# An attention batch with three banks for maxima and its side work in two shared banks

### Which function is being tuned?

```python
qkv = (x @ w_qkv).reshape(Bx, Tx, 3, H, HD)
q, k, v = ...
scores = jnp.einsum('bhqd,bhkd->bhqk', q, k) * SCALE
scores = jnp.where(causal[None, None], scores, -jnp.inf)
q_proj = jnp.einsum('bhtd,hd->bht', q[..., :8], head_dirs)
k_proj = jnp.einsum('bhtd,hd->bht', k[..., :8], head_dirs)
scores = scores + head_scales[None, :, None, None] * (q_proj[..., :, None] * k_proj[..., None, :])
attn = jax.nn.softmax(scores, axis=-1)
out = jnp.einsum('bhqk,bhkd->bhqd', attn, v)
return out_transposed_to_tokens @ w_out
...
h = _layernorm(x, axis=-1) * (1 + ca) + sa
x = x + ga * _L1_attn_ref(h, ...)
```

### What does the change do?

A third bank takes maxima, so each of a head's three fills has its own. The products with values and the turned maxima, which had a bank to themselves, go into the side banks, and a second tile takes their copies. The query and key products go one to a head instead of two, the value product is cut in two halves (heads 5 and 11), and the other side work moves to other heads, on all engines. VectorE negates the maxima behind the second fill instead of the third. Queries and keys are stored by halves of the heads, and the first group's load waits for the first half alone.

```diff
-        MAX0, SIDE_A, PV_BANK, SIDE_B = 3, 5, 6, 7
+        MAX0, SIDE_A, MAX2, SIDE_B = 3, 5, 6, 7
+        PV_BANK = (SIDE_A, SIDE_A, SIDE_A, SIDE_B)
+        TOP_BANK = (SIDE_A, SIDE_B, SIDE_A, SIDE_A)
+        O_BANK = SIDE_B
+        OUT_BANK, DELTA_BANK = (SIDE_B, SIDE_A), (SIDE_A, SIDE_B)
...
+        MAX_BANK, MAX_DONE = (MAX0, MAX0 + 1, MAX2), (1, 3, 4)
...
-            n = 3 * h + f
-
-            if n >= 2:
-                pe.wait_ge(*mxr(b, 4 * ((n - 2) // 3) + (1, 3, 4)[(n - 2) % 3]))
+            if h:
+                pe.wait_ge(*mxr(b, 4 * (h - 1) + MAX_DONE[f]))
             elif not (isinstance(b, int) and b == 0):
-                pe.wait_ge(*mxr(b - 1, 4 * HEADS - 1 + n))
+                pe.wait_ge(*mxr(b - 1, 4 * (HEADS - 1) + MAX_DONE[f]))
             for qt, col in MAX_TILES[f]:
                 w = (qt + 1) * P
-                out = bank(MAX0 + n % 2)[:, col:col + w]
+                out = bank(MAX_BANK[f])[:, col:col + w]
...
                 pe.wait_ge(*vs(b, 1))
-                if not (isinstance(b, int) and b == 0):
-                    pe.wait_ge(*oe(b - 1, NG))
-            else:
-                pe.wait_ge(*oe(b, g))
             for kt in range(TT):
                 for hh in range(GROUP):
                     w = T - kt * P
-                    last = pe.matmul(bank(PV_BANK)[32 * hh:32 * hh + 32, kt * P:T], values[:, kt, GROUP * g + hh, :],
+                    last = pe.matmul(bank(PV_BANK[g])[32 * hh:32 * hh + 32, kt * P:T], values[:, kt, GROUP * g + hh, :],
...
             for h in range(HEADS):
+                g = h // GROUP
+                after = (i, g + 1) if g + 1 < NG else (i + 1, 0)
                 for f in range(3):
                     if f == 2 and h % GROUP == 0 and not (first and h == 0):
-                        pe.wait_ge(*neg(i, N_SHIFT * (h // GROUP + 1)))
-                        pe_pv(pe, *((i, h // GROUP - 1) if h else (i - 1, NG - 1)))
+                        pe_pv_bank_free(pe, i, h, first, last)
+                        pe_pv(pe, *((i, g - 1) if h else (i - 1, NG - 1)))
                     pe_scores(pe, i, h, f, first)
                     if h + AHEAD < HEADS:
                         pe_max(pe, i, h + AHEAD, f)
                     elif not last:
                         pe_max(pe, i + 1, h + AHEAD - HEADS, f)
-                    if f == 1 and h % GROUP == 1 and not (last and h + GROUP > HEADS):
-
-                        g = h // GROUP
-                        if g:
+                    if f == 1 and h % GROUP == 1 and not (last and g == NG - 1):
+                        if h > 1:
                             pe.wait_ge(*oe(i, g))
                         else:
-                            pe.wait_ge(*(neg(i, N_SHIFT) if first else oe(i - 1, NG)))
-                        pe_turn_max(pe, *((i, g + 1) if g + 1 < NG else (i + 1, 0)))
-                if h in (0, 1) and not last:
-                    for n in (2 * h, 2 * h + 1):
-                        if n == 0:
-                            pe.wait_ge(*hTl(i + 1, DK))
-                        elif n >= 2:
-                            pe.wait_ge(*qr(i + 1, n - 1))
-                        pe_qk(pe, n)
-                if h == 3 and not last:
-                    pe.wait_ge(*qr(i + 1, 4))
-                    pe_values(pe, i + 1)
-                if h == 4 and not first:
-                    if not last:
-                        pe.wait_ge(*ve(i + 1, 2))
-                    pe_turn_o(pe, i - 1, 3, SIDE_B)
+                            pe.wait_ge(*(hTf(i + 1, DK) if first else oe(i - 1, NG)))
+                        pe_turn_max(pe, *after)
+                if h == 0 and not last:
+                    pe.wait_ge(*hTl(i + 1, DK))
+                    if first:
+                        pe.wait_ge(*neg(i, N_SHIFT))
+                    pe_qk(pe, 0)
+                if h == 1 and not last:
+                    pe.wait_ge(*neg(i, 2 * N_SHIFT))
+                    pe_qk(pe, 1)
+                if h in (2, 3) and not last:
+                    pe.wait_ge(*qr(i + 1, h - 1))
+                    pe_qk(pe, h)
+                if h == 5 and not last:
+                    pe.wait_ge(*neg(i, 3 * N_SHIFT))
+                    pe_values(pe, i + 1, (0,))
                 if h == 5 and not first:
+                    pe.wait_ge(*(neg(i, 2 * N_SHIFT) if last else qr(i + 1, 4)))
+                    pe_turn_o(pe, i - 1, 3)
+                if h == 6 and not first:
+                    pe.wait_ge(*(neg(i, 3 * N_SHIFT) if last else ve(i + 1, 1)))
                     for f in range(DK):
                         pe_turn_tok(pe, i - 1, f)
-                if h == 7:
-                    pe.wait_ge(*(ve(i + 1, 2) if first else yl(i - 1, 2)))
-                    pe_turn_o(pe, i, 0, SIDE_B)
-                if h == 8 and not first:
+                if h == 8:
+                    pe.wait_ge(*(qr(i + 1, 4) if first else yl(i - 1, 2)))
+                    pe_turn_o(pe, i, 0)
+                if h == 9 and not first:
+                    pe.wait_ge(*on(i, 1))
                     pe_out(pe, i - 1, 0)
-                if h == 9:
+                if h == 10:
                     if not first:
-                        pe.wait_ge(*on(i, 1))
+                        pe.wait_ge(*neg(i, 4 * N_SHIFT))
                         pe_out(pe, i - 1, 1)
-                if h == 10:
-                    pe.wait_ge(*(ve(i + 1, 2) if first else dl(i - 1, 1)))
-                    pe_turn_o(pe, i, 1, SIDE_A)
+                    pe.wait_ge(*(on(i, 1) if first else dl(i - 1, 1)))
+                    pe_turn_o(pe, i, 1)
+                if h == 11:
                     if not first:
                         pe_turn_delta(pe, i - 1, 0)
+                    if not last:
+                        pe.wait_ge(*on(i, 2))
+                        pe_values(pe, i + 1, (1,))
                 if h == 12 and not first:
-                    pe.wait_ge(*xs(i - 1, 1))
+                    pe.wait_ge(*(on(i, 2) if last else ve(i + 1, 2)))
                     pe_turn_delta(pe, i - 1, 1)
                 if h == 13:
-                    pe.wait_ge(*on(i, 2))
-                    pe_turn_o(pe, i, 2, SIDE_A)
+                    pe.wait_ge(*(ve(i + 1, 2) if first else xs(i - 1, 2)))
+                    pe_turn_o(pe, i, 2)
                     if turn:
-                        pe.wait_ge(*(on(i, 1) if first else xs(i - 1, 2)))
-                        pe_turn_ln(pe, i + 2, 1)
+                        pe.wait_ge(*neg(i + 1, N_SHIFT))
+                        pe_turn_ln(pe, i + 2, 1, SIDE_A)
                 if h == 14 and turn:
-                    pe.wait_ge(*on(i, 3))
-                    pe_turn_ln(pe, i + 2, 0)
+                    pe.wait_ge(*hTf(i + 2, 1))
+                    pe_turn_ln(pe, i + 2, 0, SIDE_A)
+
+        def pe_pv_bank_free(pe, i, h, first, last):
+            if h == 0:
+                pe.wait_ge(*on(i - 1, 3))
+            elif h == GROUP:
+                pe.wait_ge(*(neg(i, N_SHIFT) if last else qr(i + 1, 3)))
+            elif h == 2 * GROUP:
+                pe.wait_ge(*(ve(i + 1, 1) if first else yl(i - 1, 1)))
+            else:
+                pe.wait_ge(*(neg(i, 4 * N_SHIFT) if first else xs(i - 1, 1)))
...
-                    if f == 2 and h % GROUP == 1 and not (last and h + GROUP > HEADS):
+                    if f == 1 and h % GROUP == 1 and not (last and h + GROUP > HEADS):
...
         def act_keep_oT(act, b, g):
             act.wait_ge(*pv(b, g + 1))
-            if not (isinstance(b, int) and b == 0 and g == 0):
-                act.wait_ge(*(otp(b, g) if g else otp(b - 1, NG)))
-            act.activation(oT[:, :], bank(PV_BANK), ACT.Copy).then_inc(oe.sem, 1)
+            if g >= 2:
+                act.wait_ge(*otp(b, g - 1))
+            elif not (isinstance(b, int) and b == 0):
+                act.wait_ge(*otp(b - 1, NG - 1 + g))
+            act.activation(oT[g % 2], bank(PV_BANK[g]), ACT.Copy).then_inc(oe.sem, 1)
...
+                    if (h, f) == (1, 0) and not last:
+                        act_qk(act, i + 1, 0)
+                    if h in (2, 3, 4) and not last:
                         if f == 0:
-                            act_qk2(act, i + 1, 1)
-                        act_qk(act, i + 1, 2 + f)
-                    if h == 3 and f < 2 and not last:
-                        act_qk2(act, i + 1, 2 + f)
-                    if h == 4 and f < 2 and not last:
-                        act_values(act, i + 1, (f,))
-                    if h == 6 and f < 2 and not first:
+                            act_qk2(act, i + 1, h - 2)
+                        if f == 1:
+                            act_qk(act, i + 1, h - 1)
+                    if (h, f) == (5, 0) and not last:
+                        act_qk2(act, i + 1, 3)
+                    if (h, f) == (6, 0) and not last:
+                        act_values(act, i + 1, (0,))
+                    if h == 7 and f < 2 and not first:
```

(59 more changed lines are left out.)

### Where does the old version spend its time?

One profiled execution on the slowest core, in us unless ns is written; L12 is line 12 of the kernel. 1 busy time (PEld: TensorE's weight loads), 2 busy tenths in 40 slices (PEclk: granted clock), 3 DMA queues, 4 the chain that ended last, 5 costly groups with the idle time before them and its releaser, 6 DMA issues. The chain is left out here.

```text
span 2681.3 us, 45165 instructions
## 1 busy us (share of the span) xinstructions
PE 2320.9 (87%) x15010; PEld 1680.5 (63%) x15010; DVE 1624.2 (61%) x3570; ACT 1314.3 (49%) x2260; POOL 435.1 (16%) x364
## 2 busy tenths in 40 slices
PE   7999999998799996588888888888888875169997
PEld 6666667666688884455555555555555565158996
DVE  4666767675444546656666666665666555766664
ACT  3565656564445554555555554555555543034442
POOL 0000000000111114210000000000000022046664
PEclk8999999999899997799989998999999987579998
DMA  4300000000000001232222222332222128145542
GB/s 113 110 0 0 0 0 0 0 0 17 15 0 0 0 0 39 50 81 76 77 71 74 72 73 70 73 76 71 72 72 72 38 92 280 47 130 123 127 93 32
DMA packets 122975, 156.64 MB, mean 58 GB/s; under 512 B 26896, under 2 KB 104096, under 8 KB 122784
## 3 DMA queue, kind: packets, MB, share of 16 engines
q1 hardware_dynamic: 104480, 129.85, 17.7%
q0 software_dynamic: 14336, 25.44, 4.9%
q10 hardware_dynamic: 4096, 0.53, 0.1%
HBM read 96.26 MB, written 58.98 MB: 58 GB/s over the span
## 5 line engine op out<-in xcount | busy, mean ns | idle before, releaser
L1386 DVE TENSOR_REDUCE at_top<-psum 128x1 f32<-128x512 f32 (+3 forms) x1024 | 456.7, 484 | 346.9 <-PE psum L1122 346.6
L1567 ACT ACTIVATE out_x<-psum 128x512 f32<-128x512 f32 (+1 forms) x768 | 385.4, 536 | 449.5 <-PE psum L1140 448.1
L1120 PE MATMUL psum<-out_x 96*128 96x512 bf16 (+3 forms) x1024 | 292.9, 312 | 59.5 <-DVE at_top L1386 42.3
L1138 PE MATMUL psum<-out_x 98*128 98x512 bf16 (+3 forms) x1024 | 289.0, 309 | 60.9 <-DMA out_x<-at_neg_top 37.8
L1122 PE MATMUL psum<-at_mask_q,at_ident_b 128*128 128x128 bf16 x1024 | 205.0, 226 | 0.0
L1120 PEld LDWEIGHTS psum<-out_x 96*128 96x128 bf16 x1024 | 102.6, 100 | 162.4 <-DVE at_top L1386 105.1
L1140 PE MATMUL psum<-at_mask_k,at_ident_b 128*128 128x128 bf16 x1024 | 202.5, 224 | 0.0
L1138 PEld LDWEIGHTS psum<-out_x 98*128 98x128 bf16 x1024 | 101.5, 99 | 159.3 <-issue 70.8
L1156 PE MATMUL psum<-out_x,at_values 128*32 128x512 f32 (+3 forms) x2048 | 165.7, 467 | 0.8 <-ACT out_x L1567 0.8
L2360 POOL DMA_INDIRECT out<-ex_result,slot_tokens x64 | 119.5, 1868 | 102.9 <-DVE ex_result L2492 88.3
L1156 PEld LDWEIGHTS psum<-out_x,at_values 128*32 128x32 f32 x2048 | 64.1, 116 | 94.3 <-issue 79.0
(11 more groups left out here) (400 smaller groups left out, 5896.1 us busy)
## 6 DMA issues: line engine op xcount, KB each, us to landing
out_x<-qk_parts SPq DMA_DIRECT2D x128, 192.0 KB
out_x<-qk_parts SPq DMA_DIRECT2D x128, 128.0 KB
qk_parts<-at_q_parts SPq DMA_DIRECT2D x96, 128.0 KB
qk_parts<-at_k_parts SPq DMA_DIRECT2D x96, 128.0 KB
x_residual<-in_x SPq DMA_DIRECT2D x16, 512.0 KB, 3.9
out_x<-qk_parts SPq DMA_DIRECT2D x128, 64.0 KB
token_rows<-ro_h_tok SPq DMA_DIRECT2D x16, 512.0 KB, 3.0
token_rows<-ro_gate_row SPq DMA_DIRECT2D x16, 512.0 KB, 4.1
```

Source lines behind the costliest of these rows:

```text
L1120: pe.matmul(out, q_stack[0:STACK, h, qt * P:(qt + 1) * P], k_stack[0:STACK, h, 0:w], start=True, stop=True)
L1138: pe.matmul(bank(bk)[:, col:col + w], k_stack[0:STACK + N_SHIFT, h, kt * P:(kt + 1) * P], q_stack[0:STACK + N_SHIFT, h, kt * P:T], start=T ...
L1386: dve.tensor_reduce(top[:, h, qt:qt + 1], bank(MAX0 + n % 2)[:, col:col + w], AX.X, ALU.max).then_inc(mxr.sem, 1)
L1567: act.activation(probs[:, slot(h), 512 * f:512 * f + w], bank(f)[:, 0:w], ACT.Exp).then_inc(ex.sem, 1)
```

### What were the times without the change?

| | us |
|---|---|
| time before, median of 3 | 2681.28 (2678.26 to 2684.83) |
| the profiled execution's own time | 2683.27 |
| its span | 2681.3 |
| TensorE busy | 2320.9 |
| VectorE busy | 1624.2 |
| ScalarE busy | 1314.3 |
| GpSimd busy | 435.1 |

### What happened to the run time?

The edit saved 3.0% of the run time.

The kernel after the change takes 2599.48 us (median of 4 runs, 2596.58 to 2605.32), the one before 2681.84 us (median of 4, 2678.26 to 2684.83): 82.4 us less, a ratio of 0.9696 with a 95% interval of 0.9674 to 0.9719.

The account below looks back on a forecast made before the run. The prediction took in-order TensorE, busy 62.00 of 70 us in attention, as the bound; removed waits and regained clock less the shared banks' charge gave 4.2 us a batch, 67 us in 16, hence 2614 us, between 2565 and 2665.

Parts of the forecast that it names:

- the sum, 4.2 us a batch: Attention batches: all gains less the charge for shared banks come to 4.2 us a batch, 67 us in 16.
- half of a loss of 3.5 us a batch: TensorE's clock in attention: granted mean 0.95 costs about 3.5 us in 70; 1.7 us of it should come back.
- the row's wait: In front of head 8, once a batch: TensorE waits 2.3 us for the row of negated maxima to land.
- fewer long gaps: TensorE in attention: fewer long gaps should give back half of the clock's loss, 1.7 us.
- 2.1 of 2.6 us of waiting for maxima: Fills of maxima: with its own bank each fill waits for the reader one fill later, removing 2.1 of 2.6 us a batch.
- 1.9 us less a batch: Row wait before head 8: earlier negation, half the value product and a turn placed before it remove 1.9 of 2.3 us.
- The earlier negation by VectorE: Ahead of head 8: VectorE negates maxima one fill earlier, given part of the 1.9 us taken off the row wait.
- The shared banks: Two side banks: heads 1, 5 and 13 wait 0.6 us each for negated maxima, 1.8 us, charged as 1.5.
- strongest way to slower: Bank handovers: a dozen stop TensorE 0.6 us each, 7.2 us a batch against 5.7 gained, ending at 2705 us; slower 0.12.
- The waits for exponentials: TensorE in attention waits 1.4 us a batch for exponentials; no gain from them was counted.
- Stores by halves and the spread side work: Steady batches: these edits move nothing that TensorE waits for, so no gain or cost was counted.

### Why was the prediction right, and where its terms were not?

The forecast was 2614 us with 2565 to 2665 as its range; the measured median is 2599.48. The direction and the range held, and the sum, 4.2 us a batch, came near the 5.0 us that the trace shows for the attention batches (79.5 us in 16). Its terms were off by more than the sum, and partly cancelled, so that the nearness of the sum is in part luck.

**The main cause.** TensorE's clock hardly falls any more, because side work now stands in the stretches that held only scores and maxima: heads 6 and 7 with the wait for the row of negated maxima behind them, and heads 2 and 3. Before, the granted clock had a mean of 0.94 over the batches; it dropped to 1.2 GHz 20 times, 15 times around heads 7 and 8 and 5 times in head 3, and stayed there for 4 to 10 us. After, it drops once, and the mean is 1.00. With the new places kept and only the third bank taken back, the kernel took 2618.38 us at a clock of 1.00, so 63.5 of the 82.4 us don't need the bank. Two runs show that the place of the work decides the clock: twelve useless products a batch added to the old kernel behind heads 6 and 7 made it 24.2 us faster (2657.62 us, clock 0.99), while the same products behind head 10 made it 44.1 us slower (2725.98 us, clock 0.95). A third shows it from the other side: with 239 of 7560 instructions left out behind heads 5 and 6 of the new kernel, it was 24.8 us slower (2624.29 us, clock 0.96). Of the 82.4 us about 42 are the clock, by the estimate that follows, and 18.9 the bank; the other 21 or so came with the new places and the edits beside them (stores by halves, earlier negation) and are not taken apart.

**The clock: half of a loss of 3.5 us a batch, 1.7 us, was to come back.** Nearly all of the loss came back, about 2.6 us a batch, so this term was too small. With the new places but only two banks of maxima, TensorE's busy time over the batches is 843.86 us against 891.55 in the old kernel, with about the same number of instructions: 47.7 us less. Counted in windows of half a microsecond, TensorE was busy at the lower level for 90 us in the old kernel and for 6 with the new places and two banks. Value products follow each other in 0.21 us at that level and in 0.12 otherwise, so about half of the difference, 42 us, is the clock; this is an estimate. The rest of the 47.7 may be short waits that are listed as busy.

The forecast read the slow products behind the row's wait as following from that wait, and took fewer long gaps as what would bring the clock back. That was half of the mechanism. Of the 15 falls of the old kernel around head 8, 7 came within the wait or about its end, but 8 began before it, and 5 more came in head 3, far from it. With the wait filled by useless products (2670.64 us, clock 0.98) 4 falls were left around head 8, three of them with no wait, and 8 came in head 3. The wait also kept the clock down longer: up to 10 us in the old kernel, about 4 with the wait filled. What in the light heads lets the clock fall is not taken apart further.

The Trainium skill says on its page TensorE: Matmul & The Clock Gate, section "A second HAM failure mode: psum-queue depth-cycling", that an engine which idles briefly between groups of products, often enough, swings between its two clock levels. This trace agrees: ahead of a fall at 1416.5 us in the old kernel, TensorE was busy 1.56 us of two and its listed waits were 0.27 and 0.56 us. The section before it, "HAM oscillation — how this bites in real kernels", tells of one long wait for a DMA that makes the clock drop. If all falls were of that kind, filling the wait in front of head 8 would have ended them. The runs agree in part: in the run that filled it the falls around head 8 went from 15 to 4, but one of these, at 1411 us, came in a batch that had no such wait at all.

**The third bank was to remove 2.1 of 2.6 us of waiting for maxima a batch.** The listed wait did vanish, from 39.0 to 0.3 us. But with the bank alone taken back the kernel took 2618.38 us, 18.9 more, which is 1.2 us a batch. In that run the listed wait is only 12.5 us, so most of its fall from 39.0 went with the new places and not with the bank. On the page Perfetto Trace Analysis, section "Matmuls", the Trainium skill advises to rotate independent groups of products through different PSUM banks, so that other engines empty one while the next is filled. The runs agree, with 18.9 us for going from two banks to three.

**The row of negated maxima was to cost 1.9 us less a batch.** It fell from 37.8 to 15.3 us, 1.4 a batch: right in kind, sized 0.5 us too high. But the row came no sooner: from the turned maxima to the scores of head 8 it took 9.61 us in a batch of the old kernel and 10.15 in one of the new. The earlier negation by VectorE, to which the forecast gave part of the term, brought nothing in these batches, as ScalarE issued the row's DMA 2.4 us behind the turned maxima before and 4.3 us after. What shortened the wait is the work that TensorE does meanwhile: with work left out behind heads 5 and 6 of the new kernel, the negation still early, it was 41.2 us.

**The shared banks were charged with 1.5 us a batch.** This was far too little, and the term that was mis-sized most. The waits for negated maxima to leave these banks come to 39.7 us, 2.5 a batch, for each took 1.05 us at heads 1 and 5 (31.4 over 30) instead of the 0.6 that was charged. Two more that the forecast didn't see, for the first turned normalization in its bank and for the first half of the values, add 29.8 us, which makes 4.3 a batch. The forecast's strongest way to slower, by which a dozen handovers of the banks cost 7.2 us a batch and eat the gain, was nearer than its chance said: TensorE's idle time fell by only 12.2 us in all. The waits for exponentials, which the forecast had left as they were, gave little: those in front of scores went from 21.2 to 5.6 us, but 10.1 us came up in front of the products with values.

**Stores by halves and the spread side work were to move nothing that TensorE waits for.** For the stores this fits the trace, which has no wait for the loads of the stacks in the steady batches of either kernel; they were not tried alone. For the spread side work it missed the main thing: the spread is what holds the clock. The 7.1 us that were gained ahead of the batches are not taken apart, as the first turned maxima come at 1113.5, 1115.0 and 1115.1 us in the three runs with added products, against 1116.5 in the old kernel, which does the same work up to there.

### What carries over to other kernels?

Look at the granted clock in windows of one or two microseconds before pricing a wait: products may be slow because of what the engine did ahead of the wait, and not only because of the wait. Count the falls over the whole stretch too, as one batch may show only one kind: here 8 of 15 began before the wait and 7 in it or about its end. Where TensorE is the bound, spread its side work so that no stretch is left with only work that other engines pace; here the idle time hardly fell, 127.9 to 115.7 us, but with its gaps broken up the clock stayed at 2.4 GHz, worth some 42 us of busy time by estimate. And test such a claim by adding useless work at the thin place and again at a full one: if the first makes the kernel faster and the second slower, the place is what counts.

### What did the runs show of the hardware that was not expected?

Useless work can pay: 192 products of 512 columns, 44 us by their own price, made the old kernel 24.2 us faster in its thin places. Busy time is no measure of work either: with about the same instructions, it went from 891.55 to 824.23 us, partly by the clock and partly because short waits, such as in the 0.35 us between two products that follow each other in 0.06 us otherwise, are counted as busy in part (up to 0.22 us there) and appear in no list of waits.
